# A selective scan with quantized feed-forward on eight cores: a quarter of the convolution on TensorE, and the loop's side work placed anew

### What is the reference?

```python
x = x + ln(sandwich(ln(x)))            # ln: layernorm over 128 channels
x = x + ln(ffn(ln(x)))
# sandwich(h): residual = h; h = ln(h)*g + b; h = h + (h @ sq_w + sq_b)
xz = h @ in_proj_w; u, z = split(xz)                 # 128 -> 2 x 256 channels
u = silu(causal_depthwise_conv(u, conv_w, 4 taps) + conv_b)
dt, B, C = split(u @ x_proj_w, [8, 24])              # 16 states
delta = softplus(dt @ dt_w + dt_b); A = -exp(A_log)
hst = exp(delta*A) * hst + delta*B*u                 # over time, for each channel and state
y = sum_n(hst * C) + u*D; y = (y * silu(z)) @ out_proj_w
y = y * (y @ srw_w + srw_b); return residual + res_scale * y
# ffn: every linear with activations and weights rounded to FP4 in blocks of 16
h = silu(fp4(x) @ fp4(w_gate).T) * (fp4(x) @ fp4(w_up).T); y = fp4(h) @ fp4(w_down).T
```

### What was edited?

In the second chunk the second channel half is no longer convolved by taps. VectorE makes four diagonal matrices of the taps, TensorE transposes that half of the input projection's weights and multiplies it by the diagonals, and four products over shifted windows of `hT` sum to the convolved values in PSUM, which ScalarE's silu reads. The copy of the first chunk's `xdbl` goes from ScalarE to VectorE. In the loop two idle transposes stand where four did, and none for the last two states; the weights' transposes, all at slot 13 before, stand at slots 9, 11 and 13; the seed products of bank `sb` move; state 15's product by C is split between ScalarE and VectorE; Pool makes four `dB` ahead of the loop where it made two, and multiplies the weights' scales at slots 6, 8 and 10 where it did at 10, 11 and 12. The fifth group of exponents goes ahead of the first end states.

```diff
-IDLE = 4
+IDLE = 2
+AHEAD = 4
-VEC_C = (5, 7, 9, 11, 13, 15)
+VEC_C = (5, 7, 9, 11, 13)
...  # Pool
-            dB_of(0)
-            dB_of(1)
+            for state in range(AHEAD):
+                dB_of(state)
             for s in range(NS):
-                if s + 2 < NS:
-                    dB_of(s + 2)
                 if EARLY + s < NB:
                     product_of(EARLY + s)
-                if s in (10, 11, 12):
-                    part = s - 10
+                if s + AHEAD < NS:
+                    dB_of(s + AHEAD)
+                if s in (6, 8, 10):
+                    part = (6, 8, 10).index(s)
...  # ScalarE
-            for c in range(C):
-                for dt in range(DT):
-                    newest_tap(c, dt)
+            newest_tap(0, 0)
+            newest_tap(0, 1)
+            newest_tap(1, 0)
             convolved(0, 0)
             convolved(0, 1)
+            act.wait_ge(S["conv_ready"], 1)
+            nc.scalar.activation(u[:, 1, chunk(1)], bank[BANK["xin", 1, 1]][:, 0:W], ACT.Silu,
+                                 bias=convb[:, 1:2]).then_inc(S["u_ready"], 1)
             act.wait_ge(S["z_ready"], 1)
             nc.scalar.activation(flat(zs), bank[BANK["z"]][:, :], ACT.Silu).then_inc(S["zs_ready"], 1)
-            nc.scalar.activation(xdbl[0:NX, chunk(0)], bank[BANK["xp", 0]][0:NX, 0:W], ACT.Copy).then_inc(dtB[0], 1)
             convolved(1, 0)
-            convolved(1, 1)
...
-                for j in range(C):
+                for j in range(C if state < NS - 1 else 1):
                     last = nc.scalar.activation(hc[:, state % HC, j], bank[TURNED[state % 2]][:, j * DI:(j + 1) * DI],
...
-                if s == 10:
+                if s == 9:
                     act.wait_ge(S["oT_ready"], 1)
...
-                if s == 12:
+                if s == 11:
                     act.wait_ge(S["oc_ready"], 1)
...
+                if s in (10, 12):
+                    w = (10, 12).index(s)
+                    act.wait_ge(S["wT_ready"], w + 1)
+                    nc.scalar.activation(wguT[:, w, :], bank[BANK[f"w{w}"]][:, 0:F], ACT.Copy).then_inc(S["wT_read"], 1)
...  # TensorE
             squeezed(0)
+            transposed(bank[BANK["inwT"]][:, 0:P], inw[:, P:DI]).then_inc(S["inwT_ready"], 1)
             squeezed(1)
-            warm(Y, FILL[2])
+            pe.wait_ge(S["diagT_ready"], 1)
+            pe.wait_ge(S["inwT_read"], 1)
+            nc.tensor.matmul(bank[BANK["inwk"]][:, :], inwT[:, :], diagT.rearrange("p k d -> p (k d)"), start=True,
+                             stop=True).then_inc(S["tapped"], 1)
             projected(0, 0)
             projected(0, 1)
             projected(1, 0)
-            projected(1, 1)
+            pe.wait_ge(S["inwk_ready"], 1)
+            for lag in range(TAPS):
+                last = nc.tensor.matmul(bank[BANK["xin", 1, 1]][:, 0:W], inwk[:, HALO - lag], hT[:, W - lag:L - lag],
+                                        start=(lag == 0), stop=(lag == HALO))
+            last.then_inc(S["conv_ready"], 1)
...  # z's products
-            warm(Y, FILL[3])
             x_projected(0)
...
-            end_states(0)
             pe.wait_ge(S["E_ready"], 6)
             exponents(4)
+            end_states(0)
...
-                    warm(n, 16 if state == 0 else IDLE)
+                    warm(n, 16 if state == 0 else IDLE if state < NS - 2 else 0)
...
+                        into = bank[DECAY[0] if state == NS - 1 and j == 1 else n]
...
+                        if state == NS - 1 and j == 1:
+                            pe.wait_ge(S["hc_vec"], len(VEC_C) + 1)
...
-                if s in (NS - 1, NS):
-                    j = s - NS + 1
...
+                if s in (9, 11):
+                    w = (9, 11).index(s)
+                    pe.wait_ge(S["wq_ready"], w + 1)
...
+                if s in (14, 15):
+                    j = 15 - s
+                    pe.wait_ge(S["row_in"], 16)
+                    pe.wait_ge(S["wT_read"], 2 if j == 1 else 4)
...  # VectorE
             normed(1)
+            dve.wait_ge(S["const_ready"], 2)
+            nc.vector.tensor_tensor(diagT[:, :, :], ident[:, :].unsqueeze(1).broadcast_to([P, TAPS, P]),
+                                    taps[:, 1].unsqueeze(2).broadcast_to([P, TAPS, P]), ALU.mult).then_inc(S["diagT_ready"], 1)
...  # hT of chunk 0
+            dve.wait_ge(S["inwT_ready"], 1)
+            nc.vector.tensor_copy(inwT[:, :], bank[BANK["inwT"]][:, 0:P]).then_inc(S["inwT_read"], 1)
...  # hT of chunk 1
-            older_taps(0)
-            older_taps(1)
+            dve.wait_ge(S["tapped"], 1)
+            nc.vector.tensor_copy(inwk.rearrange("p k d -> p (k d)"), bank[BANK["inwk"]][:, :]).then_inc(S["inwk_ready"], 1)
+            older_taps(0, (0, 1))
+            older_taps(1, (0,))
+            dve.wait_ge(S["xp_ready"], 1)
+            dve.wait_ge(S["ones_row"], 1)
+            nc.vector.tensor_copy(xdbl[0:NX, chunk(0)], bank[BANK["xp", 0]][0:NX, 0:W]).then_inc(dtB[0], 1)
...
-            by_C(NS - 1)
+            dve.wait_ge(S["hT2_ready"], NS + 1)
+            dve.wait_ge(S["hc_used"], NS - HC)
+            nc.vector.tensor_tensor(hc[:, (NS - 1) % HC, 1], bank[DECAY[0]][:, DI:2 * DI],
+                                    Ct[:, 1, NS - 1:NS].broadcast_to([P, DI]), ALU.mult).then_inc(S["hc_vec"], 1)
```

More of the change, by code:

```diff
@@ L87, in program @@
         carried = sb("carried", [P, 3])
+        diagT = sb("diagT", [P, TAPS, P])
+        inwT = sb("inwT", [P, P])
+        inwk = sb("inwk", [P, TAPS, P])
         mix = sb("mix", [P, DT * NX + DM])
@@ L155, in program @@
                  "a_exp a_ready mask_ready diagA_ready diag_ready link_v link_g mv1 rs1 rs1_kept hn_ready hnT_ready "
-                 "h1T_ready carried_ready sq_ready hT_ready xin_ready tap_ready acc_step u_ready xp_ready "
+                 "h1T_ready carried_ready sq_ready hT_ready diagT_ready inwT_ready inwT_read tapped inwk_ready xin_ready tap_ready conv_ready acc_step u_ready xp_ready "
                  "bt_ready bt_read cp_ready C_ready dp_ready b_out "
@@ L376, in convolved @@
             def convolved(c, dt):
-                act.wait_ge(S["acc_step"], DT * HALO * (c + 1) - DT + dt + 1)
+                act.wait_ge(S["acc_step"], (DT * HALO - DT + dt + 1) if c == 0 else (DT * HALO + HALO))
                 nc.scalar.activation(u[:, dt, chunk(c)], acc[:, dt, chunk(c)], ACT.Silu,
                                      bias=convb[:, dt:dt + 1]).then_inc(S["u_ready"], 1)
-            for c in range(C):
-                for dt in range(DT):
-                    newest_tap(c, dt)
+            newest_tap(0, 0)
+            newest_tap(0, 1)
+            newest_tap(1, 0)
             convolved(0, 0)
             convolved(0, 1)
+            act.wait_ge(S["conv_ready"], 1)
+            nc.scalar.activation(u[:, 1, chunk(1)], bank[BANK["xin", 1, 1]][:, 0:W], ACT.Silu,
+                                 bias=convb[:, 1:2]).then_inc(S["u_ready"], 1)
             act.wait_ge(S["z_ready"], 1)
             nc.scalar.activation(flat(zs), bank[BANK["z"]][:, :], ACT.Silu).then_inc(S["zs_ready"], 1)
-            act.wait_ge(S["xp_ready"], 1)
-            act.wait_ge(S["ones_row"], 1)
-            nc.scalar.activation(xdbl[0:NX, chunk(0)], bank[BANK["xp", 0]][0:NX, 0:W], ACT.Copy).then_inc(dtB[0], 1)
             convolved(1, 0)
-            convolved(1, 1)
             nc.scalar.preload_act_table_set("softplus")
@@ L451, in _ @@
                                          ACT.Copy).then_inc(S["outsr_ready"], 1)
+                if s in (10, 12):
+                    w = (10, 12).index(s)
+                    act.wait_ge(S["wT_ready"], w + 1)
+                    nc.scalar.activation(wguT[:, w, :], bank[BANK[f"w{w}"]][:, 0:F], ACT.Copy).then_inc(S["wT_read"], 1)
                 if s == 14:
-                    for w in range(2):
-                        act.wait_ge(S["wT_ready"], w + 1)
-                        nc.scalar.activation(wguT[:, w, :], bank[BANK[f"w{w}"]][:, 0:F], ACT.Copy).then_inc(S["wT_read"], 1)
                     act.wait_ge(S["wT_ready"], 3)
@@ L516, in x_projected @@
                     pe.wait_ge(S["mix_in"], 16)
[L517 to L520, removed]
+                for i, dt in enumerate(range(DT) if c == 0 else range(DT - 1, -1, -1)):
+                    pe.wait_ge(S["u_ready"], DT * c + i + 1)
+                    last = nc.tensor.matmul(bank[BANK["xp", c]][0:NX, 0:W], xpw[:, dt], u[:, dt, chunk(c)], start=(i == 0),
+                                            stop=(i == DT - 1))
                 last.then_inc(S["xp_ready"], 1)
@@ L616, in _ @@
                     n = TURNED[state % 2]
-                    warm(n, 16 if state == 0 else IDLE)
+                    warm(n, 16 if state == 0 else IDLE if state < NS - 2 else 0)
                     pe.wait_ge(S["scan_done"], DT * (state + 1))
                     for j in range(C):
+                        into = bank[DECAY[0] if state == NS - 1 and j == 1 else n]
```

(36 more changed lines are left out.)

### Where does the old version spend its time?

The page is one execution under the profiler, slowest core; times in us unless marked ns, Lnnn a source line. Parts: engine busy times, 40 slices in busy tenths (PEclk is TensorE's granted clock), DMA queues, the critical chain, the costliest instruction groups (busy, mean ns, idle before and its releaser), DMA issues.

```text
span 93.7 us, 1824 instructions; the slowest of 8 cores (91.6 to 93.7 us)
## 1 busy us (share of the span) xinstructions
PE 80.6 (86%) x663; PEld 66.9 (71%) x663; DVE 68.2 (73%) x162; ACT 49.7 (53%) x108; POOL 51.7 (55%) x67
## 2 busy tenths in 40 slices
PE   2999999999899795968999988999799959966840
PEld 2998885567668574758799877976699936954720
DVE  2581399599987996939989999652488852999361
ACT  0914267949787589799796766971110212321100
POOL 5279960004996979989899999300025850110040
PEclk9999999999999999999999999999999999998555
DMA  1985000000665655000000000000000000000000
GB/s 33 169 247 150 0 0 0 7 7 24 199 80 154 193 135 124 0 0 0 7 3 0 0 0 0 7 0 0 0 0 0 7 0 0 3 0 0 0 28 28
DMA packets 3805, 3.76 MB, mean 40 GB/s; under 512 B 506, under 2 KB 2772, under 8 KB 3796
## 3 DMA queue, kind: packets, MB, share of 16 engines
q1 hardware_dynamic: 3236, 3.17, 13.3%
q10 hardware_dynamic: 560, 0.48, 2.7%
HBM read 3.50 MB, written 0.15 MB: 39 GB/s over the span
## 4 chain that ended last, share of the span: by engine, by line
PE 49%; DVE 20%; POOL 11%; ACT 9%; issue 7%; POOLq 1%; DVEq 0%; ACTq 0%
PE bank L485 25%; PE bank L569 7%; POOL dB L310 6%; ACT bank L411 3%; DVE hs L837 3%; POOL wt L322 3%; PE bank L582 2%; PE bank L528 2%; PE bank L519 2%; ACT E L403 2%; PE bank L511 2%; PE bank L716 2%; ACT hc L419 2%; DVE st L857 2%; POOL E L212 1%
## 5 line engine op out<-in xcount | busy, mean ns | idle before, releaser
L485 PE MATMUL bank<-ident 128*128 128x128 f32 x240 | 33.7, 293 | 4.3 <-ACT hc L419 2.6
L485 PEld LDWEIGHTS bank<-ident 128*128 128x128 f32 x240 | 29.3, 151 | 8.3 <-ACT hc L419 3.7
L837 DVE TENSOR_TENSOR_SCAN hs<-bank,h0T,dB 128x256 f32<-128x256 f32 x32 | 21.8, 730 | 1.0 <-ACT bank L411 0.9
L310 POOL TENSOR_TENSOR dB<-du,Bbc 128x512 f32<-128x512 f32 x16 | 20.3, 1276 | 0.0
L411 ACT ACTIVATE bank<-delta,negA 128x256 f32<-128x256 f32 x32 | 14.0, 477 | 4.7 <-DVE hs L837 4.6
L212 POOL TENSOR_TENSOR E<-E,duT 128x512 f32<-128x512 f32 x8 | 10.2, 1276 | 2.0 <-ACT E L403 2.0
L403 ACT ACTIVATE E<-bank 128x512 f32<-128x512 f32 x16 | 9.0, 598 | 2.7 <-PE bank L569 2.7
L485 PE MATMUL bank<-ident,hs 128*128 128x128 f32 x64 | 9.7, 273 | 0.0
L485 PE MATMUL bank<-ident,hc 128*128 128x128 f32 x64 | 9.5, 273 | 0.0
L569 PE MATMUL bank<-diagA,rest 64*128 64x256 f32 x64 | 8.8, 399 | 0.3 <-ACT E L403 0.3
L419 ACT ACTIVATE hc<-bank,Ct 128x256 f32<-128x256 f32 x20 | 8.3, 468 | 0.5 <-PE bank L485 0.5
(11 more groups left out here) (146 smaller groups left out, 115.6 us busy)
## 6 DMA issues: line engine op xcount, KB each, us to landing
Bbc<-b_rows SPq DMA_DIRECT2D x7, 256.0 KB, 4.0
head<-in_head ACTq DMA_DIRECT2D x1, 320.0 KB, 5.3
Bbc<-b_rows SPq DMA_DIRECT2D x2, 128.0 KB, 4.3
wraw<-in_w_down SPq DMA_DIRECT2D x1, 176.0 KB, 4.5
xs<-in_x SPq DMA_DIRECT2D x1, 128.0 KB, 2.5
xs<-in_x ACTq DMA_DIRECT2D x1, 128.0 KB, 3.1
wraw<-in_w_gate SPq DMA_DIRECT2D x1, 128.0 KB, 3.9
wraw<-in_w_up SPq DMA_DIRECT2D x1, 128.0 KB, 3.9
```

The source lines that it names most:

```text
L310: nc.gpsimd.tensor_tensor(dB[:, state % HR], du1[:, :, :], row, ALU.mult).then_inc(S["dB_ready"], 1)
L485: return nc.tensor.matmul(out, src, ident[0:m, 0:m], start=start, stop=stop, is_transpose=True)
L837: nc.vector.tensor_tensor_scan(hs[:, state % HSR, dt], bank[DECAY[state % 2]][:, dt * W:(dt + 1) * W], dB[:, state % HR, dt], h0T[:, q, dt ...
```

### How fast was the old version?

| | |
|---|---|
| median of 3 runs | 95.45 us (95.38 to 95.55) |
| profiled execution | 95.48 us, span 93.7 us on its slowest core, 91.6 to 93.7 over the cores |
| busy on that core | PE 80.6, VectorE 68.2, Pool 51.7, ScalarE 49.7 us |
| VectorE busy, 28.7 to 62.2 us | 29.7 us |
| granted TensorE clock | 1.00 from 8 to 79 us, 0.74 from 79 us to the end |
| chain that ended last | PE 49%, DVE 20%, POOL 11%, ACT 9% |

### What was predicted before the run?

VectorE was taken as the fullest engine between first and last scan, TensorE and Pool close; behind the last scan, TensorE's queue and the product by C. 95.45 + 0.9 - 1.4 - 1.0 = 93.95, taken as 94.0 us; range 93.0 to 95.5.

### Faster or slower?

The kernel now needs 2.7% less time.

The changed kernel took 92.91 us (92.76 to 92.98, 4 runs) against 95.5 us for the kernel before on the same chip (95.38 to 95.55, 4 runs); the ratio is 0.9728 with a 95% interval of 0.9711 to 0.9745. The forecast was 94.0 us with a range of 93.0 to 95.5, so the gain was larger than forecast and the time lies just under the range.

What follows compares the result with a forecast made beforehand.

Steps and rivals of the forecast that it cites:

- a loss of 0.9 us: Ahead of the loop: the first scan comes 0.9 us later, from later first exponents and the moved fifth group of exponents.
- its two parts: Ahead of the loop: everything up to the first exponents slips 0.6 us; the fifth exponents add some 0.3 us before the first scan.
- 1.4 us back: Between first and last scan: fewer idle transposes and the vanished wait of the product by C together return 1.4 us.
- the wait of state 13's product by C: In the loop: its 0.72 us wait behind the bunched weight transposes should go.
- a cycle through TensorE, ScalarE and TensorE: In the loop: it holds four idle transposes of 0.60 us; two remain, 0.3 us less a round.
- VectorE's waits for the rounding pieces: In the loop: VectorE waited 2.3 us for ScalarE's pieces, on a cycle through TensorE that fewer idle transposes shorten.
- 1.0 us was forecast: Last scan to gating: of 3.5 us, sixteen remaining transposes at 0.15 us take 2.4 us, so 1.0 us goes.
- The way to slower: Whole kernel: the 0.9 us stays, the loop returns nothing, the granted clock falls below 1.0; 96.4 us, chance of slower 0.17.

### Why the forecast fell short of the gain

The main cause of the gain is that TensorE's queue holds fewer idle transposes. Two a state instead of four, and none for the last two states, take the kernel before from 95.5 to 93.74 us by themselves; putting four back into the changed kernel takes it from 92.91 to 94.40 us. The rest of the gain lies at the end of the loop: a wait ahead of the last scan is gone, about 0.8 us, and some 0.6 us behind that scan, where a seed product (the bias row written into the output bank `sb`) no longer stands. Against this stands a loss of 0.86 us ahead of the loop.

**Ahead of the loop: a loss of 0.9 us was forecast, 0.86 measured, but its two parts were missed and came out right in sum by luck.** The forecast gave 0.6 us to the convolution on TensorE and 0.3 us to the exponents placed ahead of the first end states. The first exponents did come 0.67 us later, close to the estimate, but with the convolution by taps put back the first scan came only 0.26 us sooner. With the end states put first again it came 0.59 us sooner, and the kernel took 92.18 us. The failed part is what reaches the scan. In the kernel before the start states lay ready for 0.89 us before the first scan; in the changed one they come 1.66 us later, VectorE waits 1.11 us for them and scans at once. So 0.8 us were absorbed, and not the shares that the forecast gave to each part. This loss reached the end undiminished: the loop took 31.54 or 31.55 us in each of these kernels, wherever it began.

**In the loop: 1.4 us back was forecast, 1.91 measured. This term failed most.** The forecast had 0.72 us for the wait of state 13's product by C, which leaves 0.7 us for the idle transposes; these made 1.08 us in the changed kernel and 0.88 us in the kernel before. Their mechanism was seen rightly, a cycle through TensorE, ScalarE and TensorE. But the forecast counted only VectorE's waits for the rounding pieces. Those fell from 2.3 to 1.9 us, 0.22 us a round and not 0.3: four transposes in a row take 0.60 us, but each lasts 0.27 us and they overlap, so that one more costs (0.60 - 0.27) / 3 = 0.11 us. Two more stretches were on TensorE's path: with four idle transposes the scan of state 8 came another 0.2 us later, and state 7's product by C waited 0.42 us. The forecast also took VectorE for the fullest engine of the loop; TensorE, with the idle transposes, was busy 29.9 us there and VectorE 29.7.

The wait for state 13's product was laid to the bunched transposes of the weights, and that reason was incomplete. From the end of state 14's scan to the last scan passed 1.33 us in the kernel before, 1.52 us in it with fewer idle transposes, 0.50 us in the changed kernel, with two idle transposes or with four, and 0.62 us in the changed kernel with the nine transposes bunched again and Pool's new order kept. So the bunch costs about 0.1 us once Pool delivers early. In the kernel before TensorE stood 0.33 us for the last weights that Pool scales, with fewer idle transposes 0.96 us, and then made nine transposes in 1.16 us before it turned state 13. That Pool's order is the cause is argued from these rows and not shown, as Pool's order alone was not undone. What spreading alone would have given with Pool late stays open too; six of the nine moved away would be some 6 x 0.11 = 0.7 us, an estimate, so that either remedy may have done most of it.

**Behind the last scan: 1.0 us was forecast, 1.29 measured.** The reason was right: TensorE's queue stands there, and idle transposes and a seed product go. The estimate charged 0.15 us for each of sixteen needed transposes, 2.4 us; the stretch took 2.20 us, as twelve of them ran in 1.47 us, 0.12 us each. Fewer idle transposes alone brought it from 3.49 to 2.90 us. Splitting the last product by C gave 0.13 us in the trace and nothing in the time (92.93 against 92.91 us). The other 0.57 us of the step to 2.20 is about the length of the moved seed product, 0.69 us with its pipelining; it wasn't moved alone.

**The clock did not fall.** The way to slower rested on a lower granted clock with fewer idle transposes; its 96.4 us was 95.45 + 0.9, without a price for the clock. From 29 to 77 us the clock stayed at 1.00 on the slowest core, which is the 2.4 GHz level, with TensorE busy 27.34 of 31.60 us in the loop. One transposition lasts 273 ns by its record, while twelve in a row cost 0.12 us each, and what a removed one gives back is the latter. The Trainium skill, "TensorE: Matmul & The Clock Gate", Part 4: PE-mode transpose, states some 275 ns for one in a kernel's context, beside a figure for bf16 data; the trace agrees for these of fp32.

Loop and tail were each sized too small, by 0.5 and 0.3 us. With the three measured terms the sum is 95.45 + 0.86 - 1.91 - 1.29 = 93.11 us, still just inside the range of 93.0 to 95.5; the last 0.2 us, which put the time 0.09 us under it, came from outside these stages.

### What carries over to other kernels?

A transposition of the identity that keeps TensorE warm costs its place in an in-order queue once the engine is on the loop's cycle: count the idle ones on every turn of the cycle and in the drain behind the last producer, and try fewer while the granted clock holds. When a consumer waits behind a bunch of side work, look at what the bunch itself waited for; here the bunch cost 0.1 us in the loop once its input came early, and 0.7 to 0.9 us more in the two kernels where its input came late. Work that is moved to an engine with room (the convolution to TensorE) must be charged by when its results arrive and not by the engine's load: here it delayed the path by 0.26 us.

### What did the runs show of the hardware?

A drop of the granted clock can strike one core and not another in the same execution. In the kernel with the nine transposes bunched, TensorE stood 0.84 us once on core 7 and was busy 3.16 of 4.00 us in that stretch; over the next 5 us the core's clock was 0.67 on average, so most of it at the 1.2 GHz level, and twelve transposes took 2.77 us. The seven other cores, busy 3.17 of 4.00 us there after a stop of 0.83 us, kept 1.00 and took 1.47 us for the same transposes. The times of this kernel spread from 94.21 to 95.82 us, where those of the changed kernel and of the other experiments spread by 0.2 to 0.7 us; in four of its six runs above 95 us one or two cores had a mean clock of 0.942 to 0.945, and in the four runs below 94.5 us no core was under 0.958. The Trainium skill, "TensorE: Matmul & The Clock Gate", Part 1, What's actually happening, says that the chip's watch of activity runs free of the kernel's start, so that the same kernel can warm at another point from run to run; one profile here agrees with such a chance in falling as well, and does not prove it.

Transposes alone brought TensorE to its fast pace. In the kernel before nothing but transposes ran on it up to 8.9 us (slowest core):

```profile
1.66 6.36 PE L485 MATMUL bank<-ident 128*128 128x128 f32 x30 [1.66 <-POOL ones L256]
...
8.29 0.60 PE L485 MATMUL bank<-ident 128*128 128x128 f32 x4
```

The thirty idle ones took 0.21 us each, and the four from 8.29 us took 0.60 us, as four do in the loop. The Trainium skill, "TensorE: Matmul & The Clock Gate", Part 4: PE-mode transpose, says that full clock doesn't engage for transposes, and here the measurement decides otherwise. The granted clock in the profile's rows read 1.00 for the slow opening as well, so in these profiles it can't be relied on there.
